# A graph layer and a Mamba-2 block on eight cores: x laid out in four parts, and the call order of four engines rewritten

**Profiler page.** How to read it: one execution, slowest core, us unless ns; L and a number is a source line. 1 busy time by engine, 2 the same in 40 slices (tenths; PEclk the granted TensorE clock), 3 DMA queues, 4 the chain that set the end, 5 groups by cost and what they waited for, 6 DMA issues and landing times.

```text
span 192.8 us, 3405 instructions; the slowest of 8 cores (188.5 to 192.8 us)
## 1 busy us (share of the span) xinstructions
PE 158.7 (82%) x1000; PEld 99.7 (52%) x1000; DVE 135.1 (70%) x431; ACT 121.5 (63%) x313; POOL 80.4 (42%) x116
## 2 busy tenths in 40 slices
PE   0000097979999999999999999996999999999984
PEld 0000053544654665445453666563767767578874
DVE  0521857166858898342983699899999899968881
ACT  2140435374965998124598859997978897884830
POOL 7800413202333357222012144518394677369831
PEclk9999999999999999999999999999999999999995
DMA  4999999999999630000003000300003010031011
GB/s 92 307 164 315 336 307 288 307 329 315 342 269 352 228 113 3 2 0 0 0 0 82 3 0 2 85 2 0 3 0 78 7 54 2 10 79 54 3 54 54
DMA packets 11473, 22.38 MB, mean 116 GB/s; under 512 B 1216, under 2 KB 4416, under 8 KB 11456
## 3 DMA queue, kind: packets, MB, share of 16 engines
q1 hardware_dynamic: 11456, 22.17, 38.6%
HBM read 19.55 MB, written 1.05 MB: 107 GB/s over the span
## 4 chain that ended last, share of the span: by engine, by line
PE 33%; DVE 21%; DMA 15%; ACT 14%; issue 7%; POOL 4%; SPq 3%; DVEq 0%; ACTq 0%; POOLq 0%
DMA work<-in_adj_t 15%; PE bank L1335 14%; DVE graph L949 5%; PE bank L1326 4%; ACT graph L603 2%; ACT xn L544 2%; PE bank L1502 2%; ACT graph L522 2%; POOL rs L380 2%; PE bank L1405 2%; PE bank L1462 2%; PE bank L1472 2%; DVE graph L990 2%; DVE state L980 1%; SPq L304 1%
## 5 line engine op out<-in xcount | busy, mean ns | idle before, releaser
L1335 PE MATMUL bank<-graph,xd 128*128 128x512 f32 x128 | 63.0, 608 | 16.7 <-DVE xd L827 16.7
L515 ACT ACTIVATE graph<-graph 128x512 f32<-128x512 f32 (+7 forms) x26 | 19.8, 761 | 31.3 <-DVE graph L800 31.3
L1335 PEld LDWEIGHTS bank<-graph,xd 128*128 128x128 f32 x128 | 21.9, 195 | 32.9 <-DVE xd L827 19.7
L800 DVE TENSOR_TENSOR graph<-graph,work 128x512 f32<-128x512 f32 (+7 forms) x26 | 22.7, 875 | 22.1 <-DMA work<-in_adj_t 22.0
L363 POOL TENSOR_TENSOR rsd<-deg,half 128x1 f32<-128x1 f32 x16 | 10.0, 628 | 48.3 <-DVE deg L813 48.3
L949 DVE SCALAR_TENSOR_TENSOR graph<-graph,w_late 128x512 f32<-128x512 f32 x36 | 28.2, 809 | 0.1
L1326 PEld LDWEIGHTS bank<-ident,graph 128*128 128x128 f32 x120 | 14.6, 142 | 22.6 <-issue 9.1
L1326 PE MATMUL bank<-ident,graph 128*128 128x128 f32 x120 | 17.8, 278 | 10.0 <-ACT graph L515 10.0
L1405 PE MATMUL bank<-xnT,w_late 128*128 128x512 f32 x40 | 21.3, 617 | 0.0
L522 ACT ACTIVATE graph<-bank 128x512 f32<-128x512 f32 (+3 forms) x36 | 18.5, 518 | 2.5 <-PE bank L1326 2.2
L603 ACT ACTIVATE graph<-bank,ncum 128x128 f32<-128x128 f32 x64 | 18.3, 378 | 1.9 <-PE bank L1428 1.8
(11 more groups left out here) (116 smaller groups left out, 319.6 us busy)
## 6 DMA issues: line engine op xcount, KB each, us to landing
graph<-in_adj SPq DMA_DIRECT2D x5, 448.0 KB, 12.3
work<-in_adj_t SPq DMA_DIRECT2D x5, 448.0 KB, 13.6
graph<-in_adj SPq DMA_DIRECT2D x5, 384.0 KB, 13.8
work<-in_adj_t SPq DMA_DIRECT2D x5, 384.0 KB, 14.5
graph<-in_adj SPq DMA_DIRECT2D x5, 320.0 KB, 11.2
work<-in_adj_t SPq DMA_DIRECT2D x5, 320.0 KB, 13.5
graph<-in_adj SPq DMA_DIRECT2D x6, 256.0 KB, 6.1
work<-in_adj_t SPq DMA_DIRECT2D x6, 256.0 KB, 6.6
```

Source lines behind the costliest of these rows:

```text
L515: a_.activation(cols, cols, ACT.Relu, accum_out=rsp[:, j, slot:slot + 1]).then_inc(relu_done, 1)
L800: v_.tensor_tensor(cols, cols, at[n % RING][:, 0:(b - a) * P], ALU.add).then_inc(added, 1)
L1335: ins = t_.matmul(p_lap[q][:, :], xd[:, k, :], S_[:, k, q * LT:(q + 1) * LT], start=(k == 0), stop=(k == KT - 1))
```

**Starting point.**

- time, median of 3 runs: 194.34 us (193.56 to 194.69)
- the profiled execution: its time, span of its slowest core: 194.49 us, 192.8 us
- TensorE busy in the span of core 1: 158.7 us (82%)
- VectorE, ScalarE, GpSimd busy: 135.1, 121.5, 80.4 us
- core 1, 80 to 110 us: TensorE, VectorE busy: 29.62, 17.20 us
- eight product matmuls in a row (L1335), chain of waits: 3.44 us
- bytes moved by DMA: 22.38 MB, 16 engines

**Reference program.**

```python
def _L0_gnn_ref(H, W, A):                     # H = layernorm(x), A = adj
    HW = jnp.einsum('bnf,fo->bno', H, W)
    A_norm = jax.nn.relu((A + A.T) * 0.5)
    D = jnp.sum(A_norm, axis=1)
    ...
    DAD = d_inv_sqrt[:, None] * A_norm * d_inv_sqrt[None, :]
    L_norm = jnp.eye(N, dtype=H.dtype) - DAD
    out = jnp.einsum('nm,bmo->bno', L_norm, HW)
    return jax.nn.relu(out)

def mamba2_block(x, W_in, conv_w, conv_b, dt_bias, A_log, D, norm_w, W_out, W_lin, b_lin):
    zxbcdt = x @ W_in
    z, xBC, dt = jnp.split(zxbcdt, [D_INNER, D_INNER + CONV_DIM], axis=-1)
    ...                                        # causal conv of 4 taps, silu, softplus(dt)
    Y_diag = jnp.einsum('bcln,bcsn,bhcls,bcshp->bclhp', Cc, Bc, Lmat, xdt)
    states = jnp.einsum('bcln,bhcl,bclhp->bchpn', Bc, decay_states, xdt)
    ...                                        # scan over the 16 chunks
    Y_off = jnp.einsum('bcln,bchpn,bhcl->bclhp', Cc, prevs, jnp.exp(A_cum))
    Y = (Y_diag + Y_off + xh * D[:, None]).reshape(Bsz, L, D_INNER)
    Y = Y * jax.nn.silu(z)
    Y = Y * jax.lax.rsqrt(jnp.mean(Y * Y, axis=-1, keepdims=True) + EPS) * norm_w
    return (Y @ W_out) @ W_lin + b_lin

x = x + _L0_gnn_ref(_layernorm(x), L0_gnn_W, adj)
x = x + _L0_ffn_ref(_layernorm(x), L0_ffn_W_in, ...)
```

**Patch.** The host writes x as four contiguous blocks (tiles 0, 1 to 3, 4 to 8, 9 to 15), one for each of the four transfers that load it; before, each transfer took a stretch out of every row of one (128, 16, 128) array. The calls in the lists of GpSimd, ScalarE, VectorE and TensorE are the same calls, but stand in another order throughout. Below are the transfer, the start of each list, a stretch of VectorE's list in the chunk stage, and the host's part. The list of SyncE is as it was.

```diff
@@ -299,7 +299,8 @@
                 if a == j and j in X_CUT:
                     i = X_CUT.index(j)
                     part = slice(j, X_CUT[i + 1])
-                    sp.dma_start(x1[:, part, :], x[:, part, :]).then_inc(x_in[i], 16)
+                    own = slice(j * P * F, X_CUT[i + 1] * P * F)
+                    sp.dma_start(x1[:, part, :], x[own].rearrange("(p c f) -> p c f", p=P, f=F)).then_inc(x_in[i], 16)
                 cols, take = slice(a * P, b * P), slice(PIECE_AT[n], PIECE_AT[n + 1])
                 sp.dma_start(S_[:, j, cols], adj[take].rearrange("(p c) -> p c", p=P)).then_inc(piece_in[n], 16)
                 wait(sp, added, n - RING + 1)
...
@@ -449,55 +450,55 @@
             clear_pads()
             bias(0)
             rs2_pow(1)
+            bias(1)
             decayed_x(0, 0)
             scaled_c(0, 0)
+            decayed_x(0, 1)
             scaled_c(0, 1)
-            decayed_x(0, 1)
             scaled_c(0, 2)
             rs2_pow(2)
             decayed_x(0, 2)
             decayed_x(0, 3)
             scaled_c(0, 3)
             gate(0, 0)
+            gate(0, 1)
             decayed_x(1, 0)
-            gate(0, 1)
             scaled_c(1, 0)
...
-            mirrored(0)
             relu(3)
             relu(4)
+            mirrored(0)
             relu(5)
+            mirrored(1)
             relu(6)
-            mirrored(1)
-            table(ACT.Exp, 3)
             relu(7)
             mirrored(2)
-            table(ACT.Exp, 1)
+            table(ACT.Exp, 3)
             relu(8)
+            mirrored(3)
             relu(9)
-            mirrored(3)
             relu(10)
             mirrored(4)
             mirrored(5)
             mirrored(6)
...
 
+            stats(0)
             add(0)
-            stats(0)
             add(1)
             add(2)
             add(3)
+            degree(0)
+            normed_x(0)
+            diagonal(0)
+            stats(1)
             add(4)
-            degree(0)
-            diagonal(0)
             add(5)
-            stats(1)
+            degree(1)
+            normed_x(1)
+            diagonal(1)
+            add(6)
             stats(2)
-            degree(1)
-            normed_x(0)
-            diagonal(1)
-            normed_x(1)
-            add(6)
             add(7)
+            stats(3)
             degree(2)
-            stats(3)
             add(8)
+            diagonal(2)
+            out_weights()
...
@@ -1201,109 +1202,109 @@
             skip(0, 3)
             link(2, 10)
             decayed_g(1, 0)
-            operands(1, 0)
-            next_state(0, 3)
             cum_part(2, 0)
             cum_part(2, 1)
+            conv_tap(2, 0, 2)
             cum_part(2, 2)
-            conv_tap(2, 0, 2)
+            operands(1, 0)
             cum_part(2, 3)
-            operands(1, 1)
             decayed_g(1, 1)
+            next_state(0, 3)
             conv_tap(2, 0, 1)
             gnn(3)
             residual(3)
+            operands(1, 1)
             stats2(3)
+            aggr2(3)
             skip(1, 0)
             next_state(1, 0)
-            aggr2(3)
+            mean_square(0)
+            conv_tap(2, 0, 0)
+            decayed_g(1, 2)
...
 
 
+            product(0, 1)
             mirror(0)
-            product(0, 1)
+            product(0, 2)
             mirror(1)
             product(1, 1)
+            product(0, 0)
             mirror(2)
-            product(0, 0)
+            product(1, 0)
+            out_weights()
+            product(1, 2)
             product(0, 3)
-            product(1, 3)
-            product(0, 2)
-            out_weights()
             mirror(3)
-            product(1, 0)
+            mirror(4)
             product(2, 3)
-            mirror(4)
-            product(2, 2)
             mirror(5)
             product(2, 1)
+            product(2, 2)
+            product(3, 2)
+            product(3, 0)
             product(2, 0)
-            product(3, 1)
...
@@ -1756,7 +1757,8 @@
         "early": _np.concatenate([laid[name] for name in EARLY], axis=1),
         "late": _np.concatenate([laid[name] for name in LATE], axis=1),
     }
-    xs = [_np.ascontiguousarray(w["x"][c].reshape(KT, P, F).transpose(1, 0, 2)) for c in range(CORES)]
+    xs = [_np.concatenate([w["x"][c].reshape(KT, P, F)[a:b].transpose(1, 0, 2).ravel() for a, b in zip(X_CUT, X_CUT[1:])])
+          for c in range(CORES)]
     given["x"] = xs[0]
     shared, args = {}, []
     for name in _INS:
```

More of the change, by code:

```diff
@@ L633, in _ @@
             mirrored(6)
+            mirrored(7)
             relu(11)
-            mirrored(7)
+            mirrored(8)
+            mirrored(9)
             relu(12)
             relu(13)
-            mirrored(8)
-            mirrored(9)
             mirrored(10)
+            mirrored(11)
             relu(14)
-            mirrored(11)
             mirrored(12)
+            relu(15)
             mirrored(13)
             mirrored(14)
-            relu(15)
+            mirrored(15)
             relu(16)
+            mirrored(16)
             relu(17)
-            mirrored(15)
-            mirrored(16)
             mirrored(17)
             mirrored(18)
+            relu(18)
             mirrored(19)
-            relu(18)
             mirrored(20)
@@ L659, in _ @@
             mirrored(23)
+            relu(20)
             mirrored(24)
-            relu(20)
             mirrored(25)
@@ L668, in _ @@
             mirrored(29)
+            relu(23)
             mirrored(30)
-            relu(23)
             mirrored(31)
@@ L689, in _ @@
             silu_x(0, 0)
+            table(ACT.Silu, 0)
+            silu_x(0, 2)
             silu_z(0, 1)
-            silu_x(0, 2)
             norm2(1)
+            silu_z(0, 0)
             silu_x(0, 1)
-            silu_z(0, 0)
             normed_t(1)
-            table(ACT.Silu, 0)
             exp_e(0, 0)
@@ L707, in _ @@
             tap3(1, 1)
+            table(ACT.Exp, 7)
             exp_l(0, 3)
@@ L710, in _ @@
             silu_z(1, 1)
-            silu_x(1, 0)
             norm2(2)
             silu_z(1, 0)
+            silu_x(1, 0)
             normed_t(2)
             exp_l(1, 0)
+            exp_dt(2)
             exp_e(0, 3)
-            table(ACT.Exp, 7)
-            exp_dt(2)
+            silu_x(1, 1)
             silu_x(1, 2)
-            silu_x(1, 1)
             tap3(2, 0)
+            exp_l(1, 1)
             graph_product(3)
-            exp_l(1, 1)
+            cum_t(2)
+            square(0, 0)
             exp_e(1, 0)
-            cum_t(2)
-            tap3(2, 2)
+            exp_e(1, 1)
             square(0, 1)
-            exp_e(1, 1)
-            square(0, 0)
             exp_l(1, 2)
             tap3(2, 1)
+            tap3(2, 2)
             exp_l(1, 3)
@@ L736, in _ @@
             silu_x(2, 0)
-            silu_z(2, 0)
             normed_t(3)
             silu_z(2, 1)
+            silu_z(2, 0)
             silu_x(2, 2)
             silu_x(2, 1)
+            table(ACT.Exp, 5)
             exp_dt(3)
+            exp_l(2, 0)
+            table(ACT.Exp, 1)
             exp_e(2, 0)
-            exp_l(2, 0)
             exp_l(2, 1)
             tap3(3, 0)
+            square(1, 0)
             square(1, 1)
@@ L749, in _ @@
             exp_e(2, 1)
-            square(1, 0)
             tap3(3, 2)
             tap3(3, 1)
+            cum_t(3)
             exp_l(2, 3)
-            table(ACT.Exp, 5)
-            cum_t(3)
             exp_e(2, 2)
@@ L760, in _ @@
             silu_z(3, 0)
+            table(ACT.Silu, 4)
+            silu_z(3, 1)
+            table(ACT.Silu, 6)
             silu_x(3, 2)
@@ L1023, in _ @@
             add(3)
+            degree(0)
+            normed_x(0)
+            diagonal(0)
+            stats(1)
             add(4)
-            degree(0)
-            diagonal(0)
             add(5)
-            stats(1)
+            degree(1)
+            normed_x(1)
+            diagonal(1)
+            add(6)
             stats(2)
-            degree(1)
-            normed_x(0)
-            diagonal(1)
-            normed_x(1)
-            add(6)
             add(7)
+            stats(3)
             degree(2)
-            stats(3)
             add(8)
+            diagonal(2)
+            out_weights()
             normed_x(2)
-            out_weights()
-            diagonal(2)
             add(9)
+            stats(4)
             degree(3)
-            add(10)
             diagonal(3)
             normed_x(3)
+            stats(5)
+            add(10)
             add(11)
-            stats(4)
             degree(4)
-            add(12)
+            stats(6)
             diagonal(4)
             normed_x(4)
+            add(12)
             add(13)
-            stats(5)
             degree(5)
-            stats(6)
             add(14)
+            add(15)
+            stats(7)
+            normed_x(5)
             diagonal(5)
[L1059 to L1062, removed]
             degree(6)
+            stats(8)
```

(120 more changed lines are left out.)

145 lines of the change are left out of this document (67 added, 78 removed).

**Effect.** The kernel now needs 3.5% less time.

The changed kernel takes 186.94 us (median of 4 runs, 186.79 to 187.65) against 193.95 us before on the same chip (193.34 to 194.69): a ratio of 0.965, 95% interval 0.960 to 0.970, about 7 us.

What follows compares the result with a forecast made beforehand. Input transfers were taken to bound the kernel until about 68 us, TensorE to 110, VectorE to 170. 194.3 - 1.3 (early products) - 0.3 (x parts) - 0.4 (chunk stage) = 192.3 us, range 189.6 to 195.2.

Steps and rivals of the forecast that it cites:

- VectorE keeps its work: From 110 to 170 us VectorE limits the kernel at 57.4 of 60 us busy, and its work stays the same.
- the reordered chunk stage: Chunk stage, where three engines are close to full: the new order of calls was counted as a gain of 0.4 us.
- The x parts: Input loads: same bytes read in one piece may land sooner and close some spread between cores, a gain of 0.3 us.
- TensorE's early products: Head, before 40 us: four matmuls (1.7 us) plus 0.3 us move into idle TensorE time; 1.3 of 2.0 us arrive.
- The way to slower: Chunk stage: one swap makes VectorE wait about 0.4 us in each of four groups, head's gain lost, 196 us; slower 0.16.

**Why the prediction was wrong.**

It forecast 192.3 us, range 189.6 to 195.2, and the measured time is 186.94 us. The direction was right; the step "VectorE keeps its work", and with it the size given to the reordered chunk stage, was wrong, and so was the size given to the layout of x. Below, the head is the time up to the first product with the graph layer's weights, the tail the time from there to the end.

- **The main cause: the order of the calls behind the head.** The prediction gave the reordered chunk stage 0.4 us. It is worth 3.6 us: the tail lasts 111.8 us before and 108.1 us after, and with the contiguous x kept and only this part's order put in, the kernel went from 191.43 to 187.03 us. This is the term that was mis-sized most.
- **"VectorE keeps its work."** This step failed. VectorE is the fullest engine from 110 to 170 us, and I took its busy time as fixed. Its 275 instructions of the tail took 89.15 us before and 85.85 us after. The 3.3 us were not work but single instructions that lasted longer beside one of GpSimd, such as a subtraction on 16 columns with 0.69 us where its like takes 0.16, or a gate with 1.31 us where the longest after took 0.42. Busy time hid a wait. That the shorter busy time goes with the shorter tail is read from traces; it was not isolated as a cause, and it is not the whole of it: with VectorE's tail order alone put back the tail was 113.2 us at a busy time of 88.12 us, so longer than with all old lists at less busy time, because VectorE waited 2.4 us more. What the runs isolated is the lists: with VectorE's tail order alone put back the tail was 113.2 us, with VectorE's alone new 112.3 us or more, with GpSimd's alone put back 110.6 us or more. The gain belongs to the lists together.
- **The x parts.** Forecast 0.3 us. Alone they gave 1.6 us (193.0 to 191.4 us), and on top of the new order about 3 us (ratios to before of 0.981 without them and 0.965 with them). In the profiles the latest core reached the graph weights at 76.7 us with them alone, and at 80.1 us before. The prediction had the sign in the table (183 to 243 GB/s, and the well-fed cores end first), and then took only a small share of a spread of 4.3 us between cores. As the slowest core sets the time, the whole of such a spread is the upper bound, and it should have been priced as such.
- **TensorE's early products.** The start was read rightly: the scaled x of row 0, forecast near 14.7 us, was begun at 14.28 to 15.16 us on the eight cores, and TensorE started at 15.41 instead of 24.08 us. But the forecast priced four early matmuls at 0.43 us each, where its own row had the first two at 2.07 us, and said that 1.3 us of the gain reach the end because TensorE is what limits. The new order in the head gave 1.05 us with the old tail and about as much with the new one (ratios to before of 0.970 without it and 0.965 with it), and neither is clear of its interval. That this is near 1.3 us is no proof of the path: in the profiles the head end moved by 0.3 us in the mean. The early products were followed by a gap, the clock fell to 0.50, and four matmuls took 3.75 us instead of 1.88. And the head ends with the last transfers, not with TensorE: the last add, which waits for one, began 0.8 us earlier, and the way from it to the graph weights took 0.5 us longer. What makes the timed 1 us out of 0.3 us is open.
- **The way to slower** (a swap that makes the full engines wait) did not happen in the change, but it is real: with VectorE's list old behind the head and the other lists new the tail was 1.4 us longer than with all old. The lists are fitted to each other.

**What to carry to other kernels.**

Busy time of an engine is not its work: compare the mean of an instruction's group with its shortest, and look at what runs beside the long ones, above all on VectorE and GpSimd. When cores of a chip end 4 us apart at the same program, price the whole spread, and look first at the layout of what they load. Do not change one engine's order alone in a kernel whose lists were laid out together, and do not count TensorE work moved into an idle head at full speed if a gap follows it.

**What was not expected of the hardware.**

- A layout of 1 MB of x, read with a pitch of 8 KiB between partitions, slowed the transfers of some cores: 226 to 254 GB/s from 5 to 15 us on four of them, at a DMA share of 0.94 to 1.02, against 290 GB/s or more on every core with the contiguous blocks alone, and 278 to 320 GB/s in all eight kernels that have them. The DMA engines were busy while less moved, and the latest core reached the graph weights 3.4 us later.
- An instruction of VectorE on 16 columns took 1.25 us beside one of GpSimd, in both kernels, and counts as busy all that time; the shortest of its group took 0.17.
- With all old or all new lists the tail repeats to 0.2 us between cores, chips and kernels on the cores whose clock does not fall: 111.7 to 111.9 us in three kernels with the old lists, 108.1 to 108.3 us in three with the new ones. So a single profile tells a difference of half a microsecond there, where the timed medians can't. In two kernels with mixed lists the clock falls at the end on many cores and the tails spread over 2.5 to 3.1 us (110.6 to 113.1 and 112.3 to 115.5 us); there only the shortest was compared.
- At the start of its work TensorE took 2.07 us for two matmuls of 512 columns at a granted clock of 1.00 in the rows, and 3.60 us for eight of them 4.5 us later.
